# An attention and mixture-of-experts block on one core: GpSimd's indirect transfers held to two in flight, with four edits around them

## The chip, the cores and the metric

The kernel runs on one core of a Trainium2 chip. The metric is the device time of one execution in microseconds, median of the runs.

## The reference

`x` has two sequences of 1024 rows of 256 numbers. Each row is normalised (mean and variance over 256, no weights) to `xn`, and two branches are added to `x`:

```python
xn = layernorm(x)
x  = x + attn(xn) + ffn(xn)

# attn: the rows regrouped into 16-number tokens, qkv = tok @ qkv_w;
# windows of 8 tokens, softmax(q*scale @ k^T) @ v, plus a depthwise convolution of v;
# projection, a layer norm over 16, added to tok, transposed back

# ffn
comb = gate(xn)            # sigmoid scores, 6 of 16 experts for each row
for e in range(16):        # 256 -> 176 -> 256
    out += comb[:, e:e+1] * ((silu(xn @ gate_proj[e].T) * (xn @ up_proj[e].T)) @ down_proj[e].T)
out += (silu(xn @ shared_gate_w.T) * (xn @ shared_up_w.T)) @ shared_down_w.T   # 256 -> 352 -> 256
```

## The kernel before

The 2048 rows lie as 16 chunks of 128 rows (a chunk is one row for each partition). The kernel has these stages.

**Normalising, routing, shared experts.** Rows are loaded and normalised into `xrow`. VectorE works out the routing in small steps (`ROUTE_PLAN` says how many of them stand behind each unit), while TensorE does the shared experts in 12 units (3 weight tiles by 4 blocks of 512 rows) through `gate_up(u)` and `down(u)`. After the third unit of a block VectorE adds the block's sum from `ps_y` to `yacc` (`y_sum`), and TensorE's next `down` that writes `ps_y` waits for it. Some jobs of the attention's qkv product (`late_jobs`) stand between the units. SP's queue writes zeros over the whole table `xs_dram` (15 MB), then loads the weights of 14 experts in one transfer (8.5 MB) and the rest later.

**Scatter.** Every row goes to 6 experts. The 96 pairs of a chunk and a choice are 96 indirect transfers on GpSimd's queue (L504), each of 128 rows of 1088 bytes, which write the rows to `xs_dram`, sorted by expert. They go out in bursts of 6 (`BURST`): ahead of each burst but the first of a group GpSimd waits until all that came before has landed. Three groups end at transfers 30, 54 and 96.

**Tile loop.** `xs_dram` is 111 tiles of 128 rows, each of one expert. SP loads tile `t` into `xg`, a ring of 7, seven tiles ahead of the loop (`load_tile`); tile 0 waits for the first scatter group, tile 15 for the second and tile 39 for the third. TensorE transposes the tile (`columns`), multiplies by gate and up weights (`gate_up_tile`), transposes the product (`middle`) and multiplies by the down weights two tiles later (`down_tile`). ACT copies the transposed tile (L622), does the silu (L630), copies the transposed product (L635) and the result to `y_s` (L646), a ring of 4, which SP's queue stores to `y_dram` (`store_tile`). VectorE does one product for each tile (L1371, behind `gate_s`). SP's queue is in order: in iteration `t` the load of tile `t + 7` stands ahead of the store of tile `t - 2`.

**Attention in the loop.** VectorE does the attention in 164 steps of about 1.2 us, `AHEAD` of them before the loop and about 1.8 behind each tile. Four times it hands a block of scores to ACT for the exponentials (L565), which need another table than the silu. The first block's exponentials stand in ACT's queue among the qkv copies ahead of the loop (`EXP_BEHIND`), the others in iterations 22, 45 and 68 (`EXP_AT`).

**Gather.** When the first 69 tiles are stored, GpSimd starts 96 indirect transfers back (L521 for 90, L530 for the last 6), each of 128 rows of 1 KB from `y_dram` into `gat`. Three of them (three chunks, one choice) make a fetch; 30 fetches go through a ring of 3 buffers, so fetch `n` waits only until VectorE has added fetch `n - 3` to `yacc` (`add_results`, L1430). Fetches from chunk 9, 12 and 15 on also wait for tiles 87, 105 and 111. VectorE's 30 additions stand in its queue at the tiles that `ADD_AT` lists, and behind the loop. The last chunk's 6 transfers are added one at a time (`last_column`), and then the last rows go out.

Of the kernel before, what the change touches and what calls it, by code (L numbers as in the profile page):

```python
# [13 lines left out]
B = 2  # L14
# [33 lines left out]
BURST = 6  # L48
# [3 lines left out]
AHEAD = 18  # L52
# [7 lines left out]
READY = {0: 0, MARKS[0] * TOP - NE + 1: 1, MARKS[1] * TOP - NE + 1: 2}  # L60
SENT = ((0, MARKS[0]), (MARKS[0], MARKS[1]), (MARKS[1], TOK))
# [24 lines left out]
HEADS_PLAN = {9: 2, 10: 2, 11: 2}  # L86
# [24 lines left out]
for _n in range(24):  # L111
    ADD_AT.setdefault(75 + 3 * _n // 2, []).append(_n)
# [13 lines left out]
def late_jobs(s):  # L126


    n = FIRST_JOBS + 2 * s
    return [i for i in (n, n + 1) if FIRST_JOBS <= i < EARLY_JOBS]  # L130
# [28 lines left out]
def build(nc, x, wall, wexp, consts, out):  # L159
    ctx = ExitStack()  # L160
    with ctx:
# [105 lines left out]
        sent = [sem(f"sent{i}") for i in range(len(SENT))]  # L267
        xg_in = [sem(f"xg_in{i}") for i in range(RING)]
        put = [sem(f"put{i}") for i in range(YRING)]
        got = [sem(f"got{i}") for i in range(BACK_RING)]  # L270
        added = sem("added")
        got_last = [sem(f"got_last{k}") for k in range(TOP)]
# [94 lines left out]
        @block.sync  # L367
        def _(sp):
            for n in range(len(XCHUNKS)):
                load_x(sp, n, 0)  # L370
                if n == 0:
                    sp.dma_start(raw[:, 0, :], wall[0]).then_inc(raw_in[0], 16)
                if n == 1:
                    sp.dma_start(cst[:, :], consts).then_inc(cst_in, 16)
            for m in (1, 2):
                sp.dma_start(raw[:, m, :], wall[m]).then_inc(raw_in[m], 16)


# [12 lines left out]
            sp.wait_ge(rows_ok, 2)  # L391
            sp.wait_ge(weights_ok, 1)
            sp.wait_ge(m_ok, UNITS)
            sp.dma_start(wrec[:, TAIL * REC:], wexp[:, TAIL * REC:]).then_inc(tail_in, 16)

            sp.wait_ge(qkv_ps, QKV_JOBS - WIN)

            def load_tile(t):

                if t in READY:  # L400
                    first, last = SENT[READY[t]]
                    sp.wait_ge(sent[READY[t]], 16 * TOP * (last - first))
# [24 lines left out]
            for i in range(len(OUT_CHUNKS)):  # L427
                store_out(sp, i, 0, out_sp)
            sp.wait_ge(out_sp, 16 * 4 * len(OUT_CHUNKS))
            for i in range(YRING):  # L430
                sp.wait_ge(put[i], 16 * len(range(i, NT, YRING)))

        @block.gpsimd
        def _(pool):
# [60 lines left out]
            for g, (first, last) in enumerate(SENT):  # L495
                for c in range(first, last):
                    if c % 4 == 0:
                        pool.wait_ge(slots_ok, c // 4 + 1)
                    for k in range(TOP):
                        n = (c - first) * TOP + k  # L500
                        if n and n % BURST == 0:
                            pool.wait_ge(sent[g], 16 * n)
                        o = c * KEEP + k
                        nc.gpsimd.indirect_dma_start(xs_dram, bass.IndirectOffsetOnAxis(slot_i[:, o:o + 1], 0), xw[:, c, :], None  # L504
                                                     ).then_inc(sent[g], 16)
# [7 lines left out]
            for n, (first, k) in enumerate(FETCHES):  # L513
                if k == 0 and first in DONE:
                    stored(first)
                if n >= BACK_RING:

                    pool.wait_ge(added, n - BACK_RING + 1)
                for c in range(first, first + WIDE):
                    o, place = c * KEEP + k, (c - first) * H  # L520
                    nc.gpsimd.indirect_dma_start(gat[:, n % BACK_RING, place:place + H], None,  # L521
                                                 y_dram[0:DONE[max(d for d in DONE if d <= first)] * P, :],
                                                 bass.IndirectOffsetOnAxis(slot_i[:, o:o + 1], 0)).then_inc(got[n % BACK_RING], 16)
            stored(LAST)
            for k in range(TOP):
                if k % WIDE == 0:

                    pool.wait_ge(added, len(FETCHES) - BACK_RING + 1 + k // WIDE)
                o, place = LAST * KEEP + k, k % WIDE * H
                nc.gpsimd.indirect_dma_start(gat[:, k // WIDE, place:place + H], None, y_dram,  # L530
                                             bass.IndirectOffsetOnAxis(slot_i[:, o:o + 1], 0)).then_inc(got_last[k], 16)

        @block.scalar
        def _(act):
# [65 lines left out]
            for u in range(UNITS):  # L600
                for n in late_jobs(u - 2)[:1]:
                    qkv_store(n)
                silu(u)
                if u:
                    hi(u - 1)
                for n in range(FIRST_JOBS) if u == 1 else late_jobs(u - 2)[1:]:
# [12 lines left out]
            def columns(t):  # L619

                act.wait_ge(xt_ps, t + 1)
# [10 lines left out]
            def middle(t):  # L632

                act.wait_ge(it_ps, t + 1)
                nc.scalar.activation(interT[:, t % 2, :], ps_y[0:HALF, t % 2 * 2 * H + H:(t % 2 + 1) * 2 * H], ACT.Copy).then_inc(it_sb, 1)  # L635

            def result(t):

                act.wait_ge(yt_ps, t + 1)
# [8 lines left out]
            def late_step(t):  # L648
                for b, piece in ATTX_AT.get(t, ()):

                    bt, br = divmod(b, 2)
                    if (b, piece) == (0, 0):

                        act.wait_ge(xn_out, 16 * 8)
                        for g, (first, last) in enumerate(SENT):
                            act.wait_ge(sent[g], 16 * TOP * (last - first))
# [33 lines left out]
            for t in range(NT + 2):  # L690
                if t >= 2:
# [15 lines left out]
        def _(pe):  # L707
# [79 lines left out]
            def gate_up(u, between):  # L787
# [6 lines left out]
                for a, (ps, done) in enumerate(((guA[u % 2], g_ps), (guB[u % 2], u_ps))):  # L794
# [6 lines left out]
                    if a == 0:  # L801
                        for n in late_jobs(between)[:1]:
                            qkv_job(n)
# [32 lines left out]
            for s in range(UNITS):  # L836
# [3 lines left out]
                for n in late_jobs(s)[1:]:  # L840
# [85 lines left out]
            pe.wait_ge(w_in, 16)  # L926
# [21 lines left out]
        def _(dve):  # L948
# [424 lines left out]

            Zt = Z.rearrange("p (t c) -> p t c", c=C)
# [46 lines left out]
            def add_results(n):  # L1421
# [3 lines left out]
                dve.wait_ge(got[n % BACK_RING], 16 * WIDE * (n // BACK_RING + 1))  # L1425
# [7 lines left out]
            def last_column():  # L1433
# [3 lines left out]
                for k in range(TOP):  # L1437
                    row_in = gat[:, k // WIDE, k % WIDE * H:k % WIDE * H + H]
                    dve.wait_ge(got_last[k], 16)
# [33 lines left out]
            for t in range(NT):  # L1473
                if t % 4 == 0:
                    group = sets[t // 4 % 2]
                    nc.vector.load(group, e_row[0:1, t:t + 4])
                    held = [nc.vector.snap(r, min_val=H, max_val=H + NE - 1) for r in group]
                middle(t, held[t % 4])
                if t == WEIGHTS_AT:
# [10 lines left out]
            for _ in late:  # L1490
                pass
# [6 lines left out]
EXP_BEHIND = 28  # L1498
EXP_AT = {next(t for t in range(NT) if quota_until(t) >= sum(WINDOW_OPS[:b]) + 17 - AHEAD): b for b in range(1, 2 * B)}

# [44 lines left out]
```

## Time and profile before

| | us |
|---|---|
| median of 3 runs | 506.95 (506.14 to 508.78) |
| the profiled execution, its own time | 504.45 |
| span of the profiled execution | 502.7 |
| PE (TensorE) busy | 418.2 |
| DVE (VectorE) busy | 354.6 |
| POOL (GpSimd) busy | 230.0 |
| ACT (ScalarE) busy | 229.3 |

The span is the time from the first to the last instruction. Views of the profile give for each instruction its start and duration, and how long its engine sat idle before it and what ended that idle time. For a transfer they give the time from issue to landing. GpSimd counts as busy while it makes the descriptors of an indirect transfer, not while the transfer runs.

### The profile page before, as it was taken

The page shows a single profiled execution, that of the slowest core. Times are in us where ns is not written, and L with a number is a line of the kernel's source. Part 1 is how long each engine was busy: PE and PEld are TensorE (multiplying, and loading weights), DVE is VectorE, ACT ScalarE, POOL GpSimd, SP SyncE. Part 2 cuts the span into 40 slices and gives each one's busy share as a digit, 9 for nine tenths or more (in the row PEclk, how much of TensorE's full clock was granted, in tenths as well). Part 3 has the DMA queues.
Part 4 walks back from the last instruction along what each step waited for, and adds up shares of the span by engine and source line. Part 5 has one row for each costly group of instructions (what it writes and reads, how often), then busy time and mean ns, then how long its engine had stood idle before and what let it go on. Part 6 is the DMA issues. An engine that isn't in the chain of part 4 may idle for free.

```text
span 502.7 us, 7203 instructions
## 1 busy us (share of the span) xinstructions
PE 418.2 (83%) x1981; PEld 321.9 (64%) x1981; DVE 354.6 (71%) x560; ACT 229.3 (46%) x625; POOL 230.0 (46%) x223
## 2 busy tenths in 40 slices
PE   4698989957569999799698999989998999999100
PEld 4587978847447777577465677757776667767100
DVE  2627593457969999899586989987983245669922
ACT  2544334213355554555267664575546644564000
POOL 2611214566676756756100000003787766478672
PEclk9585999987869999899899999998999999999755
DMA  7999999324525655454532323323667985464743
GB/s 197 344 350 351 381 433 329 114 90 173 182 100 181 224 177 155 162 165 145 164 88 85 108 88 107 110 89 107 173 190 201 234 242 162 135 185 140 213 117 94
DMA packets 63989, 91.55 MB, mean 182 GB/s; under 512 B 8016, under 2 KB 56912, under 8 KB 63440
## 3 DMA queue, kind: packets, MB, share of 16 engines
q1 hardware_dynamic: 52176, 63.02, 41.0%
q0 software_dynamic: 9216, 25.96, 16.5%
q10 hardware_dynamic: 2560, 2.10, 1.5%
q8 instruction: 19, 0.31, 0.3%
q14 instruction: 18, 0.15, 0.1%
HBM read 43.48 MB, written 47.57 MB: 181 GB/s over the span
## 4 chain that ended last, share of the span: by engine, by line
PE 37%; POOL 26%; DMA 14%; issue 11%; DVE 7%; ACT 2%; SPq 2%; POOLq 0%; DVEq 0%; ACTq 0%
POOL xs_dram L504 18%; PE gate L863 13%; PE ps_y L886 11%; DMA xs_dram<-xrow,slot_i 9%; POOL gat L521 7%; DMA gat<-y_dram,slot_i 3%; PE ps_y L879 2%; PE up L853 2%; PE gate L798 2%; PE misc L913 2%; PE up L798 1%; SPq L349 1%; DMA yacc<-x 1%; PE misc L731 1%; DVE qkv L962 1%
## 5 line engine op out<-in xcount | busy, mean ns | idle before, releaser
L521 POOL DMA_INDIRECT gat<-y_dram,slot_i x90 | 99.6, 1107 | 145.9 <-DMA y_dram<-y_s 107.6
L863 PE MATMUL gate<-wrec,xgT 128*128 x444 | 155.0, 473 | 9.8 <-ACT xgT L622 9.8
L504 POOL DMA_INDIRECT xs_dram<-xrow,slot_i x96 | 106.0, 1104 | 67.0 <-DMA xs_dram<-xrow,slot_i 35.4
L886 PE MATMUL ps_y<-wrec,interT 88*128 x444 | 119.6, 392 | 15.6 <-ACT interT L635 15.5
L886 PEld LDWEIGHTS ps_y<-wrec,interT 88*128 88x128 f32 x444 | 81.5, 191 | 56.8 <-issue 36.2
L863 PEld LDWEIGHTS gate<-wrec,xgT 128*128 128x128 f32 x444 | 78.2, 196 | 35.4 <-issue 12.7
L646 ACT ACTIVATE y_s<-ps_y 128x256 f32<-128x256 f32 x111 | 42.6, 384 | 74.8 <-PE ps_y L886 69.4
L1371 DVE SCALAR_TENSOR_TENSOR inter_s<-gate,xg,gate_s 128x176 f32<-128x176 f32 x111 | 43.6, 394 | 46.2 <-ACT gate_s L630 42.5
L630 ACT ACTIVATE gate_s<-gate 128x176 f32<-128x176 f32 x111 | 35.2, 317 | 62.1 <-PE gate L863 61.5
L1430 DVE TENSOR_TENSOR yacc<-yacc,gat 128x768 f32<-128x768 f32 x30 | 28.6, 952 | 31.9 <-DMA gat<-y_dram,slot_i 31.6
L879 PE MATMUL ps_y<-ident,inter_s 128*88 128x128 f32 x222 | 43.2, 277 | 1.3 <-DVE inter_s L1371 1.2
L853 PE MATMUL up<-ident,xg 128*128 128x128 f32 x222 | 43.9, 279 | 0.4 <-DMA xg<-xs_dram 0.4
L635 ACT ACTIVATE interT<-ps_y 88x256 f32<-88x256 f32 x111 | 42.7, 385 | 0.2
L622 ACT ACTIVATE xgT<-up 128x256 f32<-128x256 f32 x111 | 42.0, 379 | 0.3
L853 PEld LDWEIGHTS up<-ident,xg 128*128 128x128 f32 x222 | 32.1, 145 | 13.3 <-issue 1.8
L962 DVE TENSOR_TENSOR prod<-sc,qkv 128x1024 f32<-128x1024 f32 x32 | 38.4, 1215 | 0.1
L962 DVE TENSOR_TENSOR sc<-sc,prod 128x1024 f32<-128x1024 f32 x28 | 34.0, 1216 | 0.2
L962 DVE TENSOR_TENSOR prod<-qkv 128x1024 f32<-128x1024 f32 x28 | 33.7, 1217 | 0.1
L962 DVE TENSOR_TENSOR qkv<-qkv,prod 128x1024 f32<-128x1024 f32 (+1 forms) x28 | 33.0, 1178 | 0.1
L879 PEld LDWEIGHTS ps_y<-ident,inter_s 128*88 128x88 f32 x222 | 25.9, 124 | 2.5 <-DVE inter_s L1371 2.0
L559 ACT ACTIVATE qkv<-misc 128x192 f32<-128x192 f32 x44 | 16.5, 437 | 18.3 <-PE misc L760 18.3
L821 PE MATMUL ps_y<-w_hi,in_hi 128*128 128x256 f32 x48 | 15.4, 322 | 10.4 <-DVE yacc L1247 6.0
(192 smaller groups left out, 587.6 us busy)
## 6 DMA issues: line engine op xcount, KB each, us to landing
xs_dram<-zrow SPq DMA_DIRECT2D x1, 15096.0 KB, 51.5
xg<-xs_dram SPq DMA_DIRECT2D x111, 136.0 KB, 2.3
y_dram<-y_s SPq DMA_DIRECT2D x111, 128.0 KB, 2.2
wrec<-wexp SPq DMA_DIRECT2D x1, 8512.0 KB, 71.6
xn_dram<-xrow SPq DMA_DIRECT2D x8, 256.0 KB, 25.4
qkv<-xn_dram SPq DMA_DIRECT2D x8, 256.0 KB, 8.1
xs_dram<-xrow,slot_i POOLq DMA_INDIRECT x96, 2.7
gat<-y_dram,slot_i POOLq DMA_INDIRECT x96, 3.4
```

What stands on the lines that cost most here:

```text
L504: nc.gpsimd.indirect_dma_start(xs_dram, bass.IndirectOffsetOnAxis(slot_i[:, o:o + 1], 0), xw[:, c, :], None).then_inc(sent[g], 16)
L521: nc.gpsimd.indirect_dma_start(gat[:, n % BACK_RING, place:place + H], None, y_dram[0:DONE[max(d for d in DONE if d <= first)] * P, :], ba ...
L622: nc.scalar.activation(xgT[:, t % 2, :], guB[t % 2][:, 0:H], ACT.Copy).then_inc(xt_sb, 1)
L630: nc.scalar.activation(gate_s[:, t % 2, :], guA[t % 2][:, 0:I], ACT.Silu).then_inc(gate_ok, 1)
L635: nc.scalar.activation(interT[:, t % 2, :], ps_y[0:HALF, t % 2 * 2 * H + H:(t % 2 + 1) * 2 * H], ACT.Copy).then_inc(it_sb, 1)
L646: nc.scalar.activation(y_s[:, t % YRING, :], ps_y[:, t % 2 * 2 * H:t % 2 * 2 * H + H], ACT.Copy).then_inc(y_sb, 1)
L853: last = nc.tensor.transpose(guB[t % 2][:, k * P:(k + 1) * P], xg[:, t % RING, k * P:(k + 1) * P], ident[:, :])
L863: last = nc.tensor.matmul(guA[t % 2][:, 0:2 * I], xgT[:, t % 2, k * P:(k + 1) * P], wrec[:, bass.ds(record + k * 2 * I, 2 * I)], start=(k ...
L879: last = nc.tensor.transpose(ps_y[0:HALF, o:o + P], inter_s[:, t % 2, k * HALF:(k + 1) * HALF], ident[:, :])
L886: last = nc.tensor.matmul(ps_y[:, t % 2 * 2 * H:t % 2 * 2 * H + H], interT[:, t % 2, k * P:(k + 1) * P], wrec[0:HALF, bass.ds(record + KT ...
L962: do(nc.vector.tensor_tensor(o, a, b, op))
L1371: nc.vector.scalar_tensor_tensor(inter_s[:, t % 2, :], guA[t % 2][:, I:2 * I], xg[:, t % RING, bass.ds(weight, 1)], gate_s[:, t % 2, :], A ...
```

## The change

Six edits:

1. **Two in flight.** The bursts of 6 are gone. Scatter `n` waits for scatter `n - 2` to have landed, and so does each gather with the gather two before it, beside the waits it had. The semaphores alternate between two lanes (`FLIGHT = 2`), and everyone who waits for transfers waits on both lanes (`landed`).
2. **Four ahead.** SP loads tiles 4 ahead of the loop in place of 7 (`LEAD = 4`). The ring stays at 7.
3. **Copies around the exponentials.** `EXP_AT` now holds all four blocks, in iterations 1, 23, 46 and 69, and none stands ahead of the loop. In such an iteration ACT does the exponentials straight behind `gate(t)`, and VectorE does `columns(t + 2)`, `result(t - 2)` and `middle(t - 1)`, and in the next iteration `middle(t)`. `AHEAD` falls from 18 to 16.
4. **Shared results sooner.** `y_sum` of a block stands at the end of unit 3, 6 and 9 and no longer in unit 4, 7 and 10, and the early qkv jobs are spread in another way (`late_jobs`).
5. **Weights by expert.** The transfer of 8.5 MB becomes 14 of 0.6 MB.
6. **Additions.** 19 of the 30 additions stand in the loop, from tile 76 on, 1.8 tiles apart (24, from tile 75, 1.5 apart before). Two stand between the steps of the last normalisation.

```diff
-BURST = 6
+LEAD = 4
+FLIGHT = 2
-AHEAD = 18
+AHEAD = 16
...
-HEADS_PLAN = {9: 2, 10: 2, 11: 2}
+HEADS_PLAN = {7: 2, 8: 2, 9: 1, 11: 2}
...
-for _n in range(24):
-    ADD_AT.setdefault(75 + 3 * _n // 2, []).append(_n)
+for _n in range(19):
+    ADD_AT.setdefault(76 + 9 * _n // 5, []).append(_n)
...
+        def landed(engine, lanes, n):
+            for i, lane in enumerate(lanes):
+                if len(range(i, n, FLIGHT)):
+                    engine.wait_ge(lane, 16 * len(range(i, n, FLIGHT)))
...
-            sp.dma_start(wrec[:, 0:TAIL * REC], wexp[:, 0:TAIL * REC]).then_inc(w_in, 16)
+            for e in range(TAIL):
+                sp.dma_start(wrec[:, e * REC:(e + 1) * REC], wexp[:, e * REC:(e + 1) * REC]).then_inc(w_in, 16)
...
-            for t in range(RING):
+            for t in range(LEAD):
                 load_tile(t)
             for t in range(NT + 2):
-                if t + RING < NT:
-                    load_tile(t + RING)
+                if t + LEAD < NT:
+                    load_tile(t + LEAD)
...
-                        if n and n % BURST == 0:
-                            pool.wait_ge(sent[g], 16 * n)
...
+                if n >= FLIGHT:
+                    pool.wait_ge(sent[n % FLIGHT], 16 * (n // FLIGHT))
...
-                for c in range(first, first + WIDE):
-                    o, place = c * KEEP + k, (c - first) * H
+                for i in range(WIDE):
+                    c, m = first + i, WIDE * n + i
+                    if m >= FLIGHT:
+                        pool.wait_ge(got[m % FLIGHT], 16 * (m // FLIGHT))
...
-                if n == EXP_BEHIND:
-                    exponentials(0)
...
             for t in range(NT + 2):
-                if t >= 2:
+                if t >= 2 and t - 1 not in EXP_AT and t - 2 not in EXP_AT:
                     middle(t - 2)
                 if t < NT:
                     gate(t)
-                if t >= 2:
-                    result(t - 2)
-                if t + 2 < NT:
-                    columns(t + 2)
                 if t in EXP_AT:
                     exponentials(EXP_AT[t])
+                else:
+                    if t >= 2:
+                        result(t - 2)
+                    if t + 2 < NT:
+                        columns(t + 2)
...
-                if u % SHARED == 1 and u > 1:
-                    y_sum(u // SHARED - 1)
...
+                if u % SHARED == 0 and u > 0:
+                    y_sum(u // SHARED - 1)
...
+                if t - 1 in EXP_AT:
+                    tile_middle(t - 1)
                 middle(t, held[t % 4])
+                if t in EXP_AT:
+                    tile_columns(t + 2)
+                    if t >= 2:
+                        tile_result(t - 2)
+                    tile_middle(t - 1)
...
-            for _ in late:
-                pass
+            for i, _ in enumerate(late):
+                if i % 2:
+                    add_results(sums.value())
```

The new functions are copies of ACT's on VectorE:

```python
            def tile_columns(t):
                dve.wait_ge(xt_sb, t)
                dve.wait_ge(xt_ps, t + 1)
                nc.vector.tensor_copy(xgT[:, t % 2, :], guB[t % 2][:, 0:H]).then_inc(xt_sb, 1)

            def tile_middle(t):
                if t:
                    dve.wait_ge(it_sb, t)
                dve.wait_ge(it_ps, t + 1)
                nc.vector.tensor_copy(interT[:, t % 2, :], ps_y[0:HALF, t % 2 * 2 * H + H:(t % 2 + 1) * 2 * H]).then_inc(it_sb, 1)
```

## Rows read from the trace of the kernel before

**Rows 1.** The page: the chain that ended last, shares of the span by line.

```profile
POOL xs_dram L504 18%; PE gate L863 13%; PE ps_y L886 11%; DMA xs_dram<-xrow,slot_i 9%; POOL gat L521 7%; DMA gat<-y_dram,slot_i 3%; PE ps_y L879 2%; PE up L853 2%; PE gate L798 2%; PE misc L913 2%; PE up L798 1%; SPq L349 1%; DMA yacc<-x 1%; PE misc L731 1%; DVE qkv L962 1%
```

**Rows 2.** Waits: engine, line, awaited; us in total, times, longest.

```profile
POOL xs_dram L504 <- DMA xs_dram<-xrow,slot_i: 35.4, 13, 8.2
...
POOL gat L521 <- DVE yacc L1430: 13.3, 6, 4.3
...
PE gate L863 <- ACT xgT L622: 9.8, 1, 9.8
```

**Rows 3.** Timeline of POOL, scatters: start, duration, idle before, releaser.

```profile
75.20 1.21 POOL L504 DMA_INDIRECT xs_dram<-xrow,slot_i  x1 [6.62 <-DVE slot_i L1202]
...
81.78 0.96 POOL L504 DMA_INDIRECT xs_dram<-xrow,slot_i  x1 [0.30 <-issue]
90.97 0.96 POOL L504 DMA_INDIRECT xs_dram<-xrow,slot_i  x1 [8.23 <-DMA xs_dram<-xrow,slot_i]
...
240.63 0.96 POOL L504 DMA_INDIRECT xs_dram<-xrow,slot_i  x1 [0.31 <-issue]
```

**Rows 4.** Transfers: 66 to 75 (packets, MB), then scatters 75-90, 90-125, 125-170 (median us to landing).

```profile
q1 hardware_dynamic: 112, 3.81, 98.5%
...
xs_dram<-xrow,slot_i POOLq DMA_INDIRECT x6, 7.8
...
xs_dram<-xrow,slot_i POOLq DMA_INDIRECT x23, 2.5
...
xs_dram<-xrow,slot_i POOLq DMA_INDIRECT x29, 2.8
```

**Rows 5.** Timelines of SP and ACT around tile 39.

```profile
229.01 0.43 SPq L411 DMA_DIRECT2D y_dram<-y_s  x1
243.21 0.32 SPq L406 DMA_DIRECT2D xg<-xs_dram  x1
...
253.78 0.32 ACT L630 ACTIVATE gate_s<-gate 128x176 f32<-128x176 f32 x1 [0.23 <-PE gate L863]
```

**Rows 6.** Busy time of L1371 in two windows: one instruction for each tile.

```profile
140.00:240.00 100.00, 14.04 (x36) 0.94 0.52 164
260.00:340.00 80.00, 10.72 (x28) 1.00 0.32 96
```

**Rows 7.** Transfers of the page: tile loads, KB, median us to landing.

```profile
xg<-xs_dram SPq DMA_DIRECT2D x111, 136.0 KB, 2.3
```

**Rows 8.** Timeline of ACT, the silus around the third block's exponentials.

```profile
270.24 0.32 ACT L630 ACTIVATE gate_s<-gate 128x176 f32<-128x176 f32 x1
...
276.02 0.32 ACT L630 ACTIVATE gate_s<-gate 128x176 f32<-128x176 f32 x1
```

**Rows 9.** Groups of VectorE, kept apart by shape: a copy out of PSUM.

```profile
L1046 DVE COPY prod<-misc 128x256 f32<-128x256 f32 x1 | 0.4, 415 | 0.0
```

**Rows 10.** Gathers, median us to landing: 346-380, 346-425, 425-495, and the one at 438.08.

```profile
gat<-y_dram,slot_i POOLq DMA_INDIRECT x22, 3.4
...
gat<-y_dram,slot_i POOLq DMA_INDIRECT x51, 3.9
...
gat<-y_dram,slot_i POOLq DMA_INDIRECT x45, 3.0
...
gat<-y_dram,slot_i POOLq DMA_INDIRECT x1, 3.0
```

**Rows 11.** Timelines of POOL and VectorE: three gathers, the last addition.

```profile
346.47 0.98 POOL L521 DMA_INDIRECT gat<-y_dram,slot_i  x1 [104.88 <-DMA y_dram<-y_s]
...
438.08 0.94 POOL L521 DMA_INDIRECT gat<-y_dram,slot_i  x1 [4.27 <-DVE yacc L1430]
...
493.62 0.95 POOL L530 DMA_INDIRECT gat<-y_dram,slot_i  x1 [0.30 <-issue]
...
496.51 0.42 DVE L1444 TENSOR_TENSOR yacc<-yacc,gat 128x256 f32<-128x256 f32 x1 [0.42 <-DMA gat<-y_dram,slot_i]
```

More of the change, by code:

```diff
@@ L126, in late_jobs @@
 def late_jobs(s):
-    n = FIRST_JOBS + 2 * s
-    return [i for i in (n, n + 1) if FIRST_JOBS <= i < EARLY_JOBS]
+    if s not in range(5):
+        return (), (), ()
+    n = FIRST_JOBS + (0, 2, 4, 7, 10)[s]
+    return ((n,), (), (n + 1,)) if s < 2 else ((n,), (n + 1,), (n + 2,))
 def on_vector(n):
@@ L266, in build @@
         raw_in = [sem(f"raw_in{i}") for i in range(SHARED)]
-        sent = [sem(f"sent{i}") for i in range(len(SENT))]
+        sent = [sem(f"sent{i}") for i in range(FLIGHT)]
         xg_in = [sem(f"xg_in{i}") for i in range(RING)]
         put = [sem(f"put{i}") for i in range(YRING)]
-        got = [sem(f"got{i}") for i in range(BACK_RING)]
+        got = [sem(f"got{i}") for i in range(FLIGHT)]
         added = sem("added")
-        got_last = [sem(f"got_last{k}") for k in range(TOP)]
         masks, zeros, gen, stat = sem("masks"), sem("zeros"), sem("gen"), sem("stat")
@@ L400, in load_tile @@
                 if t in READY:
-                    first, last = SENT[READY[t]]
-                    sp.wait_ge(sent[READY[t]], 16 * TOP * (last - first))
+                    landed(sp, sent, READY[t])
                 if t >= RING:
@@ L494, in _ @@
             pool.wait_ge(weights_ok, 1)
[L495 to L500, printed above, removed]
-                        if n and n % BURST == 0:
-                            pool.wait_ge(sent[g], 16 * n)
-                        o = c * KEEP + k
-                        nc.gpsimd.indirect_dma_start(xs_dram, bass.IndirectOffsetOnAxis(slot_i[:, o:o + 1], 0), xw[:, c, :], None
-                                                     ).then_inc(sent[g], 16)
+            for n in range(TOK * TOP):
+                c, k = divmod(n, TOP)
+                if n % (4 * TOP) == 0:
+                    pool.wait_ge(slots_ok, c // 4 + 1)
+                if n >= FLIGHT:
+                    pool.wait_ge(sent[n % FLIGHT], 16 * (n // FLIGHT))
+                o = c * KEEP + k
+                nc.gpsimd.indirect_dma_start(xs_dram, bass.IndirectOffsetOnAxis(slot_i[:, o:o + 1], 0), xw[:, c, :], None
+                                             ).then_inc(sent[n % FLIGHT], 16)
             def stored(c):
@@ L600, in _ @@
             for u in range(UNITS):
-                for n in late_jobs(u - 2)[:1]:
+                first, second, last = late_jobs(u - 2)
+                for n in first:
                     qkv_store(n)
+                if u == UNITS - 1:
+                    hi(u - 1)
                 silu(u)
-                if u:
+                if 0 < u < UNITS - 1:
                     hi(u - 1)
-                for n in range(FIRST_JOBS) if u == 1 else late_jobs(u - 2)[1:]:
+                for n in range(FIRST_JOBS) if u == 1 else second + last:
                     qkv_store(n)
@@ L615, in _ @@
                     qkv_store(n)
-                if n == EXP_BEHIND:
-                    exponentials(0)
             def columns(t):
+                if t - 3 in EXP_AT:
+                    act.wait_ge(xt_sb, t)
                 act.wait_ge(xt_ps, t + 1)
@@ L637, in result @@
             def result(t):
+                if t + 1 in EXP_AT:
+                    act.wait_ge(y_sb, t)
                 act.wait_ge(yt_ps, t + 1)
@@ L654, in late_step @@
                         act.wait_ge(xn_out, 16 * 8)
-                        for g, (first, last) in enumerate(SENT):
-                            act.wait_ge(sent[g], 16 * TOP * (last - first))
+                        landed(act, sent, TOK * TOP)
                     act.wait_ge(att_ok, b + 1)
@@ L800, in gate_up @@
                     last.then_inc(done, 1)
-                    if a == 0:
-                        for n in late_jobs(between)[:1]:
-                            qkv_job(n)
+                    for n in late_jobs(between)[a]:
+                        qkv_job(n)
             def down(u):
@@ L839, in _ @@
                 down(s)
-                for n in late_jobs(s)[1:]:
+                for n in late_jobs(s)[2]:
                     qkv_job(n)
@@ L925, in _ @@
             columns(1)
-            pe.wait_ge(w_in, 16)
+            pe.wait_ge(w_in, 16 * TAIL)
             pe.wait_ge(tail_in, 16)
@@ L1372, in middle, with tile_result @@
                                                gate_s[:, t % 2, :], ALU.mult, ALU.mult).then_inc(mid_ok, 1)
+            def tile_columns(t):
[7 more added lines that the diff above has]
+                nc.vector.tensor_copy(interT[:, t % 2, :], ps_y[0:HALF, t % 2 * 2 * H + H:(t % 2 + 1) * 2 * H]).then_inc(it_sb, 1)
+            def tile_result(t):
+                if t:
+                    dve.wait_ge(y_sb, t)
+                dve.wait_ge(yt_ps, t + 1)
+                if t >= YRING:
+                    dve.wait_ge(put[t % YRING], 16 * (t // YRING))
+                nc.vector.tensor_copy(y_s[:, t % YRING, :], ps_y[:, t % 2 * 2 * H:t % 2 * 2 * H + H]).then_inc(y_sb, 1)
             Zt = Z.rearrange("p (t c) -> p t c", c=C)
@@ L1424, in add_results @@
                 acc = yacc[:, first * H:(first + WIDE) * H]
-                dve.wait_ge(got[n % BACK_RING], 16 * WIDE * (n // BACK_RING + 1))
+                landed(dve, got, WIDE * (n + 1))
                 if sums.value():
@@ L1438, in last_column @@
                     row_in = gat[:, k // WIDE, k % WIDE * H:k % WIDE * H + H]
-                    dve.wait_ge(got_last[k], 16)
+                    landed(dve, got, WIDE * len(FETCHES) + k + 1)
                     if k + 1 < TOP:
@@ L1494, in _ @@
             last_column()
-EXP_BEHIND = 28
-EXP_AT = {next(t for t in range(NT) if quota_until(t) >= sum(WINDOW_OPS[:b]) + 17 - AHEAD): b for b in range(1, 2 * B)}
+EXP_AT = {next(t for t in range(NT) if t and quota_until(t) >= sum(WINDOW_OPS[:b]) + 17 - AHEAD): b for b in range(2 * B)}
 def kernel(**inputs):
```

12 lines of the change are left out of this document (8 added, 4 removed).

## The prediction

> **What bounds the kernel now.** I read the chain that ended last first [rows 1]. Its two largest kinds that are no arithmetic are GpSimd's: the scatters with their landings (18% and 9%) and the gathers with theirs (7% and 3%). The rest is mostly TensorE in the tile loop. Next came the timelines of GpSimd, SP and ACT, and they cut the span into four parts, each with one bound:
>
> - 0 to 75.2: routing, up to the first scatter [rows 3].
> - 75.2 to 243.2: the scatters. The last is issued at 240.63 [rows 3], and SP, which has issued nothing since 229.01, issues the load of tile 39 at 243.21 [rows 5]. The tile loop runs beside this, with 36 tiles by 240 [rows 6].
> - 243.2 to 346.5: tiles 39 to 68. Tile 39's silu comes at 253.8 [rows 5], and the first gather at 346.47, released by the store of tile 68 [rows 11].
> - 346.5 to 502.7: 96 gathers, the last issued at 493.62, the last addition at 496.51, then 6.2 us of stores and end [rows 11]. GpSimd waits only 13.3 us of it for VectorE's additions [rows 2].
>
> The reader should see that GpSimd's queue is the bound in the second and the fourth part, together 324 us, though GpSimd is idle for over half of the span. So what the first edit does to the pace of indirect transfers decides.
>
> **The pace with two in flight.** Back to back GpSimd starts one transfer each 1.26 us (six starts from 75.20 to 81.78 take 6.58, and the first of them is long; elsewhere 0.96 plus 0.30) [rows 3]. With two in flight, transfer n starts when n - 2 has landed, plus some 0.3 us for the wait. If a landing takes L after issue, the pace is (L + 0.3)/2. It stays at 1.26 only for L below 2.2, and no median of any window is that small: scatters take 7.8, then 2.5, then 2.8 [rows 4], gathers 3.4 in the loop, 3.9 with the burst of reloads around 390, and 3.0 late [rows 10].
>
> Is L itself made long by what is in flight? Over the whole stretch a gather starts each 147/96 = 1.53 us [rows 11], so 3.4/1.53, a little over two, are in flight on average now, and two will not be a much quieter neighbourhood. The gather at 438.08 came behind a pause of 4.27 us [rows 11], longer than any landing around it, and took 3.0 all the same [rows 10], the median of its stretch. So I take L as it is. The bounds are the shortest windows (2.5 for a scatter, 2.7 as my estimate for a gather from the same difference to 3.0) and the longest (3.9).
>
> By the Trainium skill ("DMA: Bandwidth & Descriptors", Anatomy of one DMA) a transfer from GpSimd has about 2.0 us of fixed cost plus its bytes at 436 GB/s, whatever else is in flight. That makes 2.3 us for 128 KB, and with the 0.95 us of making the descriptors an estimate of 3.25, so a pace of 1.78. The rows' 3.4 and 3.0 lie on both sides of it. By the page alone the 96 gathers would take 170 us, 9 less than my sum.
>
> **Scatters.** The first six take 15.8 us now (75.20 to 90.97), because each needs 7.8 to land while the weights load in packets of 34 KB (3.81 MB in 112) [rows 4]. Edit 5 makes these packets a seventh as long, so fewer bytes stand in front of a scatter's rows. I take 12 us for the first six. At the later L of 2.5 it would be 9; at 7.8 it would be 24 with two in flight, which is the price if the shorter packets don't help. For the other 90 I use the waits behind bursts: 35.4 less the first 8.2 is 27.2 over 12 waits [rows 2], 2.27 us each behind a transfer of about 1.05, so a cycle of 3.3 for two transfers and 1.65 each. That gives 75.2 + 12 + 90 x 1.65 = 236 for the last landing, against 243.2. The bounds: at L = 2.5 (pace 1.4) 213, at 3.6 (pace 1.95) 263.
>
> The same page (Queues, rings and completion order) says that an engine of the transfer hardware alternates between queues packet by packet. By that rule the 7.8 us should fall with edit 5, and the 7.8 against 2.5 us agrees.
>
> **Tiles up to 68.** The loop itself can start sooner. TensorE loses 9.8 us at its first tile to ACT, which stands at the first block's exponentials [rows 2], and edit 3 takes them away. Edit 4 takes some waits for `y_sum` too. But this gain ends at tile 39. The first 30 scatters land by 75.2 + 12 + 24 x 1.65 = 127, the first silu can come 5 us later at 132, and at 2.7 a tile (36 in at most 100 us [rows 6]) tile 39's comes at 237, while the last scatter allows it only at 242 (below). So what edits 3 and 4 save ahead of tile 39 is waited away there; they would show if the scatters were done before 231.
>
> Edit 2 does count. Now SP stands at the load of tile 39 seven tiles ahead, and the stores of tiles 30 on stand behind it. `y_s` fills, ACT stops, and tile 39's silu comes 10.6 us after its load is issued [rows 5]. Four ahead, only three tiles fewer are held, and the loop gets to tile 38. Tile 39 then needs the issue (0.3), the load (2.3 [rows 7]) and some 3 us of transposes, copy and product: 242, so 12 us sooner than 253.8. The shorter lead costs nothing elsewhere: a load issued four ahead has three tiles, 8 us, to land in 2.3.
>
> Exponentials: two blocks lie between tiles 39 and 68. Around the third block the silus are 5.78 apart [rows 8], against 2.86 at the usual pace (28 in 80 us [rows 6]), so 2.9 are lost, some of which the ring lets the loop catch up; I take 2 to 3 for either block. With VectorE's copies ACT still does the exponentials and both table loads between two silus, by the trace's gaps some 4 us. VectorE pays four copies of 0.415 [rows 9] and some waits on TensorE for each. I count 3.5 us saved for both, with bounds 0 and 6. The first gather is then at 346.5 - 12 - 3.5 = 331.
>
> **Gathers.** 54 of them read the first 69 tiles, most of them beside the loop: at L = 3.4 the pace is 1.85 and they take 100, at the median 3.9 of the whole stretch 2.1 and 113. The burst of reloads around 390 is met by either, so I take 110. The other 42 go at L = 3.0, pace 1.65: 69 us. Together 179 us where the present kernel needs 150 (346.5 to 496.5). VectorE's additions and GpSimd's 13.3 us of waits for them [rows 2] are hidden under this: a fetch takes 5.5 us and an addition comes each 1.8 tiles, 4.9 us, so VectorE will wait for gathers, and the loop with it, but nothing on the path waits for the loop any more. The reordered additions therefore cost and bring nothing.
>
> The sum is 331 + 179 + 6 = 516 for the span against 502.7, 2.65% more. The profiled execution's own time was 504.45 and the median 506.95; 506.95 x 1.0265 = 520.
>
> **The rivals.**
>
> - *A (this forecast):* landings keep their length, the gathers lose more than tiles 39 to 68 gain. Span 505 to 530.
> - *B, faster:* with fewer in flight each lands sooner, because its own neighbours made it slow. For it: L rises with traffic, 2.5 in the quiet stretch, 3.4 in the loop. Against it: the gather behind the pause. With gathers at 2.9 (pace 1.6) and scatters at 2.6 (1.45) the scatters end at 218, the loop's own pace sets the first gather, 5 us sooner at 326, and the end is 326 + 154 + 6 = 486, so 490 for the median. It turns at a gather pace of (502.7 - 6 - 331)/96 = 1.73, which is L = 3.15. The page's sentence (Latency and other measured facts) that a lighter load of the memory makes the fixed cost smaller speaks for this one; no row here shows by how much.
> - *C, slower still:* GpSimd always waits for the later of two uneven lanes, and the long landings set the pace: 2.1 for all gathers and 1.85 for the scatters. Then the scatters end at 254, the first gather comes at 349, and the end is 349 + 201 + 6 = 556; half way between A and this is 536.
> - *D, no change:* gathers at the turning pace, 1.7 to 1.75, and the time comes out within a few us of before.
>
> **How the numbers follow.** A 0.54, B 0.24, C 0.14, D 0.08. The forecast is A's 520. Leaving out the fastest part of B and the slower half of C gives 494 to 538; A alone is 509 to 535. About 0.5% is what a measurement of this kernel can tell from no change. A and C are slower: 0.68. B is faster: 0.24. D is the same: 0.08.
>
> **What would show it.** The median time between starts of gathers: 1.85 in the loop and 1.65 behind it, by A. GpSimd's idle time before L521 should be put down to its own transfers and no longer to "issue". The last scatter lands at 236, and SP's gap before tile 39's load shrinks to under 6 us. Tile 39's silu comes about 6 us after that load, and the first gather at 331. The two silus around an exponential are 4 us apart, not 5.8. The prediction is wrong if gathers land in under 3.1 us on average, or if the first gather comes before 320.

## The result, and the profile after

| | before | after |
|---|---|---|
| median of 10 runs, us | 505.18 (501.97 to 509.3) | 553.71 (549.54 to 557.11) |
| span of the profiled execution | 502.7 | 548.1 |
| its own time | 504.45 | 550.1 |

The ratio is 1.095, with a 95% interval of 1.090 to 1.100. I had forecast 520 (ratio 1.0265) and a range of 494 to 538. The kernel did become slower, for the reason that I gave, but by more than three times as much.

The chain that ended last, shares of the span, by engine and by line (`L514` are the scatters, `L534` the gathers), of the kernel after:

```profile
DMA 50%; PE 22%; POOL 11%; issue 9%; DVE 4%; SPq 1%; ACT 1%; POOLq 0%; DVEq 0%; ACTq 0%
DMA xs_dram<-xrow,slot_i 25%; DMA gat<-y_dram,slot_i 24%; PE gate L886 7%; PE ps_y L909 6%; POOL xs_dram L514 5%; POOL gat L534 5%; PE up L876 1%; PE gate L822 1%; PE ps_y L902 1%; SPq L359 1%; PE up L822 1%; PE misc L755 1%; DMA yacc<-x 1%; PE misc L784 1%; PE ps_y L844 1%
```

The reader should see that 49% of the span is now spent on landings of GpSimd's own transfers, where it was 12% [rows 1]. The same shows in the waits of the kernel after (us in total, times, longest):

```profile
POOL gat L534 <- DMA gat<-y_dram,slot_i: 57.4, 55, 5.2
POOL xs_dram L514 <- DMA xs_dram<-xrow,slot_i: 57.1, 63, 4.7
```

and the additions, for which GpSimd waited 13.3 us before [rows 2], are gone from its list. The four marks of the timeline, with the same instructions of before in [rows 3] and [rows 11]; first and last scatter, then first, 55th and last gather, of the kernel after:

```profile
72.01 1.21 POOL L514 DMA_INDIRECT xs_dram<-xrow,slot_i  x1 [5.95 <-DVE slot_i L1225]
...
251.34 0.95 POOL L514 DMA_INDIRECT xs_dram<-xrow,slot_i  x1 [0.49 <-DMA xs_dram<-xrow,slot_i]
...
349.82 1.72 POOL L534 DMA_INDIRECT gat<-y_dram,slot_i  x1 [97.52 <-DMA y_dram<-y_s]
...
464.36 1.12 POOL L534 DMA_INDIRECT gat<-y_dram,slot_i  x1 [0.50 <-issue]
...
538.84 1.07 POOL L545 DMA_INDIRECT gat<-y_dram,slot_i  x1 [0.82 <-DMA gat<-y_dram,slot_i]
```

The last scatter was to land at 236 and lands near 254, the first gather was to come at 331 and comes at 349.8, and the gathers take 192 us to the last addition at 541.7 where I had 179. The first gather is 19 late and the gathers are 13 too long, and together these are the 32 us between 516 and 548.

What lies between the last landing and the first gather came within a microsecond of the forecast in all, 96 us against 95, but not in its parts. The issue of tile 39's load by SP's queue, and ACT's silu of tile 39 (the 40th of the 111 silus, as the one of [rows 5] is), of the kernel after:

```profile
253.85 0.32 SPq L417 DMA_DIRECT2D xg<-xs_dram  x1
...
262.29 0.32 ACT L649 ACTIVATE gate_s<-gate 128x176 f32<-128x176 f32 x1 [0.23 <-PE gate L886]
```

That is 8.4 us, where it was 10.6 [rows 5] and I had 6. From this silu to the first gather are 87.5 us, where I had 89. Before the load SP had issued nothing since 240.25, so this gap is 13.6 us and did not shrink to under 6, as the forecast's list of signs had it. The silus around the third block's exponentials on ACT:

```profile
281.52 0.32 ACT L649 ACTIVATE gate_s<-gate 128x176 f32<-128x176 f32 x1 [0.70 <-PE gate L886]
281.86 1.28 ACT L580 ACT_TABLE_LOAD   x1
283.15 1.06 ACT L580 ACTIVATE sc<-sc 128x1024 f32<-128x1024 f32 x1
284.23 1.28 ACT L649 ACT_TABLE_LOAD   x1
285.52 0.32 ACT L649 ACTIVATE gate_s<-gate 128x176 f32<-128x176 f32 x1
```

They are 4.0 us apart, as forecast, against 5.78 [rows 8].

### The profile page after: what moved, and what is told of

It is laid out like the page before. It is cut to its first block, busy times and chain, and to the rows that moved or that the text cites. A ratio compares the mean times of both kernels' runs of the same rounds, so it can differ in the third digit from the quotient of the medians.

```text
span 548.1 us, 7278 instructions
## 1 busy us (share of the span) xinstructions
PE 422.7 (77%) x1981; PEld 323.5 (59%) x1981; DVE 359.2 (66%) x575; ACT 225.7 (41%) x610; POOL 246.8 (45%) x223
## 4 chain that ended last, share of the span: by engine, by line
DMA 50%; PE 22%; POOL 11%; issue 9%; DVE 4%; SPq 1%; ACT 1%; POOLq 0%; DVEq 0%; ACTq 0%
DMA xs_dram<-xrow,slot_i 25%; DMA gat<-y_dram,slot_i 24%; PE gate L886 7%; PE ps_y L909 6%; POOL xs_dram L514 5%; POOL gat L534 5%; PE up L876 1%; PE gate L822 1%; PE ps_y L902 1%; SPq L359 1%; PE up L822 1%; PE misc L755 1%; DMA yacc<-x 1%; PE misc L784 1%; PE ps_y L844 1%
## 5 line engine op out<-in xcount | busy, mean ns | idle before, releaser
L534 POOL DMA_INDIRECT gat<-y_dram,slot_i x90 | 108.4, 1204 | 168.9 <-DMA y_dram<-y_s 97.5
L514 POOL DMA_INDIRECT xs_dram<-xrow,slot_i x96 | 113.3, 1181 | 72.9 <-DMA xs_dram<-xrow,slot_i 57.1
L909 PEld LDWEIGHTS ps_y<-wrec,interT 88*128 88x128 f32 x444 | 83.0, 194 | 49.2 <-issue 28.3
L669 ACT ACTIVATE y_s<-ps_y 128x256 f32<-128x256 f32 x108 | 41.4, 383 | 67.7 <-PE ps_y L909 66.5
L876 PE MATMUL up<-ident,xg 128*128 128x128 f32 x222 | 44.5, 282 | 20.1 <-DMA xg<-xs_dram 20.1
L641 ACT ACTIVATE xgT<-up 128x256 f32<-128x256 f32 x107 | 40.5, 379 | 21.8 <-PE up L876 21.6
L656 ACT ACTIVATE interT<-ps_y 88x256 f32<-88x256 f32 x103 | 39.8, 386 | 0.6 <-PE ps_y L902 0.3
L482 POOL TENSOR_TENSOR in_lo<-sil,in_hi 128x512 fp32r<-128x512 f32 x4 | 5.2, 1312 | 34.4 <-ACT in_hi L596 34.4
```

Of the source, the lines that this page charges most:

```text
L641: nc.scalar.activation(xgT[:, t % 2, :], guB[t % 2][:, 0:H], ACT.Copy).then_inc(xt_sb, 1)
L669: nc.scalar.activation(y_s[:, t % YRING, :], ps_y[:, t % 2 * 2 * H:t % 2 * 2 * H + H], ACT.Copy).then_inc(y_sb, 1)
L876: last = nc.tensor.transpose(guB[t % 2][:, k * P:(k + 1) * P], xg[:, t % RING, k * P:(k + 1) * P], ident[:, :])
L909: last = nc.tensor.matmul(ps_y[:, t % 2 * 2 * H:t % 2 * 2 * H + H], interT[:, t % 2, k * P:(k + 1) * P], wrec[0:HALF, bass.ds(record + KT ...
```

## The experiments

The runs below vary how many transfers are in flight. Each ratio is to the kernel before as it ran beside that experiment (medians of 503.1 to 504.8). The constant `FLIGHT` is split in two, `FLIGHT` for scatters and `BACK` for gathers, and the waits and lanes use them. "Gathers" is the time from the first to the last start.

| run | in flight: scatters, gathers | other | ratio (95%) | last scatter starts | first gather | gathers |
|---|---|---|---|---|---|---|
| before (profile) | bursts of 6, ring of 9 | | 1 | 240.6 | 346.5 | 147.2 |
| after (profile) | 2, 2 | | 1.095 (1.090 to 1.100) | 251.3 | 349.8 | 189.0 |
| e1 | 6, 6 | | 1.016 (1.009 to 1.023) | 208.8 | 326.7 | 175.0 |
| e2 | 6, 2 | | 1.050 (1.041 to 1.059) | 207.9 | 326.2 | 189.2 |
| e3 | 2, 6 | | 1.063 (1.055 to 1.070) | 250.6 | 349.4 | 174.2 |
| e4 | 2, 2 | kernel before with edit 1 alone | 1.109 (1.101 to 1.118) | 249.0 | 355.8 | 188.4 |
| e5 | 6, 6 | old additions | 0.989 (0.984 to 0.993) | 208.0 | 326.4 | 158.8 |
| e6 | 6, 6 | seven ahead | 0.994 (0.991 to 0.997) | 208.3 | 326.6 | 162.0 |
| e7 | 6, 6 | old additions, seven ahead | 0.976 (0.970 to 0.981) | 208.4 | 328.3 | 149.1 |
| e8 | 2, 2 | one weight transfer | 1.097 (1.091 to 1.103) | 249.7 | 347.8 | 188.6 |
| e9 | 6, 6 | kernel before, window of six | 0.976 (0.969 to 0.983) | 210.4 | 334.9 | 146.7 |
| e10 | 3, 3 | old additions, seven ahead | 0.977 (0.969 to 0.986) | 223.1 | 327.7 | 154.9 |
| e11 | 2, 2 | old additions, seven ahead | 1.099 (1.090 to 1.109) | 251.8 | 355.2 | 191.0 |
| e12 | 1, 1 | old additions, seven ahead | one run, 814.38 us | 369.3 | 472.4 | 331.0 |

### The limit of two against the other edits: e1 to e4

```diff
-FLIGHT = 2
+FLIGHT, BACK = 6, 6      # e1; 6, 2 in e2; 2, 6 in e3
```

and e4 is the kernel before with edit 1 alone:

```diff
-BURST = 6
+FLIGHT = 2
...
-                        if n and n % BURST == 0:
-                            pool.wait_ge(sent[g], 16 * n)
+                if n >= FLIGHT:
+                    pool.wait_ge(sent[n % FLIGHT], 16 * (n // FLIGHT))
```

> The kernel after with six in flight in place of two, for scatters and gathers alike; edits 2 to 6 stay. Theory 1 (the limit of two in flight is the whole loss): the scatters go at GpSimd's own pace of 1.4 to 1.5 us and the last lands before 225, the loop's own pace then sets the first gather at about 328, and the gathers take 145 to 150 at a pace near 1.5: span 475 to 485, ratio to the kernel before 0.94 to 0.97. Theory 2 (edits 2 to 6 cost much of it themselves, by the shorter lead, the copies on VectorE or the later additions): the ratio stays above 1.02.

> The kernel after with six scatters in flight and still two gathers. Theory 1: first gather at about 328 as in the run with six for both, the gathers take the 192 us of the kernel after, span near 526, ratio 1.04 to 1.05. Theory 2: no more than 5 us below the kernel after, ratio above 1.08.

> The kernel after with two scatters in flight and six gathers. Theory 1: first gather at 350 as in the kernel after, gathers in 145 to 150, span near 504, ratio 1.00 to 1.01. Theory 2: ratio above 1.05.

> The kernel before with edit 1 alone: two in flight, and nothing else changed. Theory 1: the last scatter lands at 255 or later, the first gather comes at about 360, since the lead of seven and the exponentials ahead of the loop are back, and the gathers take 190: span 550 to 565, ratio 1.09 to 1.12, that is all of the loss of the change and a little more. Theory 2: ratio below 1.05, because the loss comes from edits 2 to 6.

e4 and e2 came as theory 1 has it, but for e4's last scatter, which landed by 251.5 and not at 255 or later. The limit alone makes the kernel before 10.9% slower, at least as much as the whole change does, so the five other edits (the title counts four) give back about 1% under it at most (1.109 against 1.095, with intervals that nearly touch): the first gather comes 6 us sooner with them. With six scatters in flight they are over 43 us sooner, but the first gather comes only 23 us sooner, at the 327 that the loop's own pace allows.

e1 and e3 missed: both ratios lie some 5% above the range of theory 1, e1 between the two theories and e3 on the side of theory 2. The gathers took 175 us in place of 150 with six in flight. The waits of e1 on GpSimd, 326 to 505, say why:

```profile
POOL gat L534 <- DVE yacc L1476: 34.9, 11, 9.6
...
POOL gat L534 <- DMA gat<-y_dram,slot_i: 7.8, 8, 3.0
```

GpSimd now waits little for its transfers and mostly for VectorE's additions, 34.9 us against 13.3 before [rows 2]. And TensorE waited for a tile in the same run:

```profile
PE up L876 <- DMA xg<-xs_dram: 7.9, 2, 7.4
```

Theory 2, in which edits 2 to 6 cost something themselves, is therefore right in part, and hidden as long as the limit of two sets the pace.

### Which of the other edits holds the gathers: e5 to e7

```diff
-for _n in range(19):
-    ADD_AT.setdefault(76 + 9 * _n // 5, []).append(_n)
+for _n in range(24):                                     # e5, e7
+    ADD_AT.setdefault(75 + 3 * _n // 2, []).append(_n)
...
-LEAD = 4
+LEAD = 7                                                 # e6, e7
```

> Six in flight for both, and the additions of the kernel before (24 in the loop from tile 75 on, 1.5 tiles apart). With six in flight and edit 6 GpSimd waited 34.9 us for VectorE's additions. Theory P (their positions cause these waits): they fall under 15 us, the gathers take 150 to 160 us from a first gather at 327, span 484 to 494, ratio 0.96 to 0.98. Theory Q (the late tile loads behind the reloads at tile 87 stall VectorE's queue and GpSimd with it): the waits stay above 25 us and the ratio above 1.00.

> Six in flight for both, edit 6 kept, tiles loaded seven ahead again. Theory Q: TensorE's wait of 7.4 us for a tile around 390 goes away, GpSimd's longest wait for an addition (9.6) falls under 4, span 498 to 503, ratio 0.985 to 1.00. Theory P: less than 4 us gained, ratio above 1.005. The scatters are over before the loop comes near tile 39, so seven ahead holds up no stores: first gather at 327 by both.

> Six in flight, additions of the kernel before and seven ahead: both suspects removed. By P and Q together: gathers at GpSimd's own pace of 1.5, some 148 us behind a first gather at 327, span 480 to 486, ratio 0.95 to 0.97, the fastest of all kernels so far. If a third cause holds the gathers, it stays above 0.98.

Both theories hold in part. GpSimd's waits for additions, in e5, in e6 and in e7:

```profile
POOL gat L534 <- DVE yacc L1476: 18.6, 7, 6.4
```

```profile
POOL gat L534 <- DVE yacc L1476: 24.5, 9, 4.8
```

```profile
POOL gat L534 <- DVE yacc L1476: 10.0, 7, 4.2
```

The old positions of the additions are worth 2.7% (1.016 to 0.989), the lead of seven 2.2% (1.016 to 0.994), both together 4.0%. The mechanism of the lead: SP's queue issues the reloads of the normalised rows (`qkv<-xn_dram` in the trace, 8 transfers of 256 KB) in iterations 87 and 88, and the loads of the next tiles stand behind them. In e5 the first load behind them took 12.1 us to land, where the median load takes 2.5, and four ahead is not enough to cover that. TensorE's stall (7.4 us in e1, 6.3 in e5) is absent with seven ahead (e6, e7). VectorE's additions stand behind its products for the tiles, so a late tile makes them late.

e7's expectation of 480 to 486 for the span was near (487.0), its ratio of 0.976 a little above the 0.95 to 0.97 expected. e5 missed by both theories (waits of 18.6 and not under 15, ratio 0.989), and e6 came as theory Q has it but for its longest wait, 4.8 and not under 4.

### The first six scatters: e8

```diff
-            for e in range(TAIL):
-                sp.dma_start(wrec[:, e * REC:(e + 1) * REC], wexp[:, e * REC:(e + 1) * REC]).then_inc(w_in, 16)
+            sp.dma_start(wrec[:, 0:TAIL * REC], wexp[:, 0:TAIL * REC]).then_inc(w_in, 16)
```

> The kernel after without edit 5: one transfer for the weights of 14 experts. My prediction said that the shorter packets make the first six scatters land sooner (12 us in place of 24); in the kernel after they took 20.5 us. If the packets matter, the first six take 25 us or more here and the time is 4 us or more above the kernel after (ratio above 1.10); if only the bytes that are queued matter, the first six stay at 19 to 22 us and the ratio at 1.09 to 1.10.

The first scatters of e8:

```profile
72.35 1.21 POOL L513 DMA_INDIRECT xs_dram<-xrow,slot_i  x1 [5.96 <-DVE slot_i L1224]
73.86 0.97 POOL L513 DMA_INDIRECT xs_dram<-xrow,slot_i  x1 [0.30 <-issue]
81.06 0.96 POOL L513 DMA_INDIRECT xs_dram<-xrow,slot_i  x1 [6.24 <-DMA xs_dram<-xrow,slot_i]
...
91.22 0.96 POOL L513 DMA_INDIRECT xs_dram<-xrow,slot_i  x1 [0.40 <-DMA xs_dram<-xrow,slot_i]
```

and of the kernel after, with the weights in 14 transfers:

```profile
73.52 0.97 POOL L514 DMA_INDIRECT xs_dram<-xrow,slot_i  x1 [0.30 <-issue]
78.12 0.96 POOL L514 DMA_INDIRECT xs_dram<-xrow,slot_i  x1 [3.64 <-DMA xs_dram<-xrow,slot_i]
...
92.53 0.96 POOL L514 DMA_INDIRECT xs_dram<-xrow,slot_i  x1 [3.86 <-DMA xs_dram<-xrow,slot_i]
```

A single landing is shorter with the short packets at first (the third scatter starts 6.1 us after the first, not 8.7), but the six take 20.5 us against 18.9, and both end at about the same moment, 91 to 92.5. Other runs with two in flight say the same: the six take 17.9 (e3) and 19.1 us (e11) with 14 transfers, and 20.1 (e4) with one. What holds them is that the DMA engines are full until then, and not how the weights are cut. It isn't the weights alone that fill them. The last of the 14 has landed at 83.7 us (the single transfer of e8 at 82.3), but SP's queue also writes the normalised rows to `xn_dram`, 8 transfers of 256 KB, and the last two of them land at 90.9 and 93.3. The prediction left them out. In the kernel after the DMA engines are 98% busy from 84 to 88 us, 81% from 88 to 92 and 24% from 92 to 96. The whole time doesn't tell edit 5 from its absence.

### The window alone, and how many it takes: e9 to e12

e9 is e4 with `FLIGHT = 6`; e10 to e12 are e7 with three, two and one in flight.

> The kernel before with a window of six in flight (each transfer waits for the one six before it) in place of bursts of six scatters and of the gathers' ring; nothing else changed, so edits 2 to 6 are absent. If the window alone carries the gain of the fastest kernel so far (ratio 0.976): last scatter lands near 211, first gather at 328 to 332, ratio 0.97 to 0.98. If edits 3 and 4 (exponentials and shared results) carry a part, the first tile waits for the first exponentials again, the first gather comes at 338 to 342, and the ratio is 0.99 to 1.00.

> Three in flight, with the additions of the kernel before and seven ahead. By a pace of (L + 0.35)/F with L of 3.5: 1.28, less than GpSimd's own 1.42 for scatters and 1.5 for gathers, so it should cost little against six: ratio 0.975 to 0.99. If uneven landings hold GpSimd in turn (each waits for one transfer and not for the mean), it lies half way to two in flight, above 1.01.

> Two in flight, with the additions of the kernel before and seven ahead: edits 1, 3, 4 and 5. Under the limit of two GpSimd's own transfers set the pace, so the additions and the lead are worth nothing there by my prediction: ratio 1.09 to 1.10, gathers 190 us. The seven tiles of lead may hold the stores back at tile 39 again, up to 10 us more. If lead and additions cost here what they cost with six in flight (4%), the ratio is 1.05 to 1.06.

> One transfer in flight, with the additions of the kernel before and seven ahead; one look for the time from issue to landing. If landings are as long alone as beside a neighbour, a gather takes 3.1 to 3.4 us on average and the pace is 3.5 to 3.75: gathers 335 to 355 us, span near 870. If neighbours make them long, they take 2.7 or less on average, the pace is 3.0 and the gathers take under 295 us.

The window of six in the kernel before (e9) gives the same 2.4% as e7 does with edits 3, 4 and 5 added (interval 1.7 to 3.1%: clear of no change, but not of 2%). These edits do save time ahead of the first gather, 328.3 against 334.9, which lies between the two expectations of e9, but e7's gathers take 2.4 us longer, and the ratios can't be told apart. What the window saves is the waits behind the bursts of scatters, 35.4 us [rows 2], of which 5.1 are left; it does nothing for the gathers (146.7 us against 147.2). The last scatter starts 30 us sooner and the first gather comes 12 us sooner. Of the versions faster than both kernels, e9 is the smallest edit: it changes only what a scatter or a gather waits for.

Three in flight can't be told from six (e10). Two are not (e11), and there the additions and the lead change nothing that can be told (1.099 against 1.095), as I had said. The seven ahead cost what edit 2 had won at tile 39: first gather at 355.2, not 349.8.

Transfers of the page (count, median us from issue to landing) with one in flight, e12:

```profile
xs_dram<-xrow,slot_i POOLq DMA_INDIRECT x96, 2.5
gat<-y_dram,slot_i POOLq DMA_INDIRECT x96, 2.8
```

with two, the kernel after:

```profile
xs_dram<-xrow,slot_i POOLq DMA_INDIRECT x96, 3.0
gat<-y_dram,slot_i POOLq DMA_INDIRECT x96, 3.1
```

and with six, e7:

```profile
xs_dram<-xrow,slot_i POOLq DMA_INDIRECT x96, 3.0
gat<-y_dram,slot_i POOLq DMA_INDIRECT x96, 3.3
```

By these medians a neighbour makes a landing 0.3 to 0.5 us longer, and five make a gather no more than 0.2 longer still. The means of the gathers grow more: 3.06 alone, 3.39 with two and 4.00 with six (64 landings known of 96). Most of that comes from the time of the reloads: without the gathers issued while these run, the means are 2.98, 3.24 and 3.31. So outside the reloads landings are nearly of one length, and the pace follows from how many are allowed. With one in flight a gather starts each 331.0/95 = 3.48 us, with two each 1.99, with three each 1.63 and with six each 1.57, where GpSimd's own issue and its waits for additions (10.0 us) are the bound. e12 lay between its two expectations (335 to 355 us by fixed landings, under 295 by neighbours): 331.

## Why the prediction was wrong

**Right.** What bounds the kernel, the mechanism and the sign. Landings keep their length outside the reloads, so two in flight cost more than tiles 39 to 68 gain. e4 shows edit 1 as the whole loss, and e12 shows that a lone transfer still needs 2.5 and 2.8 us. That the gains of edits 3 and 4 ahead of tile 39 are waited away under the limit is shown: from e4 to e11 the first silu comes 11 us sooner (149.9, 138.6), but tile 39's does not (263.1, 266.3). With the scatters done by 213, as in e9 and e7, some of it stays: the first silu comes 10.0 us sooner, tile 39's 4.3 and the first gather 6.6.

**Right by some luck.** The step from the last landing to the first gather: 95 us forecast, 96 measured. The lead of four is worth less than I had: tile 39's silu comes 8.4 us behind its load and not 6 (it is 12.0 in e11, with a lead of seven). The rest of the loop made up for it with 87.5 us in place of 89. The exponentials' term agrees: from tile 39's silu to the first gather are 92.8 us in e4 and 88.9 in e11, 3.8 saved where I had 3.5.

**The step that failed is the pace with two in flight,** (L + 0.3)/2 with the L that I gave it, in three places. The mechanism held, and its size was too small: 20.5 us for the first six scatters, 161 for the others and 192 for the gathers, where the sum has 12, 149 and 179. The first scatter started 3.2 us sooner than in the sum, which hides some of it.

*The first six scatters:* 12 us in the sum, 20.5 measured. I took edit 5 for a help. e8 shows that it is none for the six together; the right row was the 7.8 us itself [rows 4], and I had named its price of 24 and not used it.

*The other 90:* 1.65 each in the sum, (251.34 - 92.53)/89 = 1.78 measured, 12 us in all. The landing itself was right: it is 3.04 on average, which gives (3.04 + 0.27)/2 = 1.66. What the sum lacked is GpSimd's own issue. I went through the scatters of the kernel after whose landing the trace gives singly (44 behind the first six) and compared each landing with the start of the scatter two later. In 25 of them GpSimd was waiting and started 0.27 us behind the landing. In the other 19 the transfer had landed while GpSimd was still making the descriptors of the one between, and that took 1.5 us on average and up to 2.3, where an issue takes 1.18 on average over all 96. From a start to the next but one are 3.58 us on average, 3.04 of landing and 0.54 of rest. My formula holds only if the issue between always fits within the landing.

*The gathers:* 179 in the sum, 192 measured. The first 54 took 114.5 (349.82 to 464.36) against 110. The other 42 took 77.4 against 69, so 1.84 each and not 1.65. The median time between starts, which the prediction named as a sign, is 1.92 in the first 54 and 1.80 in the others, where it had 1.85 and 1.65. Five of the late ones, the kernel after:

```profile
511.64 1.15 POOL L534 DMA_INDIRECT gat<-y_dram,slot_i  x1 [0.30 <-issue]
513.43 0.95 POOL L534 DMA_INDIRECT gat<-y_dram,slot_i  x1 [0.64 <-DMA gat<-y_dram,slot_i]
515.33 0.94 POOL L534 DMA_INDIRECT gat<-y_dram,slot_i  x1 [0.95 <-DMA gat<-y_dram,slot_i]
516.58 1.40 POOL L534 DMA_INDIRECT gat<-y_dram,slot_i  x1 [0.31 <-issue]
518.39 0.94 POOL L534 DMA_INDIRECT gat<-y_dram,slot_i  x1 [0.42 <-DMA gat<-y_dram,slot_i]
```

From one start to the next but one are 3.69, 3.15 and 3.06 us. Each transfer waits for one particular transfer, and when that one has landed it still waits until GpSimd is free: 516.58 comes 0.31 us behind the end of the issue before it, with nothing awaited but "issue". Gone through in the same way (88 gathers behind the first six), a cycle has 3.97 us: 3.38 of landing on average, where the median of 3.1 hides the long ones, and 0.6 more. In 34 of the 88 the issue between was the last to end; in the other 54 the start came 0.44 us behind the landing and not 0.3. e12, where there is no issue between, has the same 0.44: 3.47 us from start to start, 3.04 of landing. For the last 42 GpSimd's issue is the smaller part of the miss. Their cycle is 3.64 where I had 3.3; 0.09 of that is the landing (3.09 and not 3.0), 0.16 the start behind it (0.46 and not 0.3) and 0.09 the issue between.

This is near to what rival C said, "GpSimd always waits for the later of two uneven lanes", except that what comes last is often GpSimd's own issue. C's 254 for the last scatter and 349 for the first gather are the measured ones to a microsecond, though it had the gathers too long at 201. I gave it 0.14. Its mechanism belonged in the sum, though its 254 rests on 12 us for the first six and 1.85 for the others, and 20.5 and 1.78 gave the same.

**Wrong, but hidden.** I wrote that the shorter lead costs nothing elsewhere and that the additions cost and bring nothing. Nothing that can be told speaks against either under the limit (e11), and for the additions the prediction gives the limit as the reason. With six in flight the additions cost 2.7% and the lead 2.2%. For the lead I had set 8 us of cover against a load of 2.3 us and forgotten the reloads of 8 x 256 KB ahead of it in SP's queue.

By the Trainium skill ("DMA: Bandwidth & Descriptors", Anatomy of one DMA) the fixed cost of a transfer is nearly constant and grows with nothing. The medians agree nearly: 2.8 us alone (e12), 3.1 and 3.3 beside others. The estimate of 3.25 us that I had made from the page is above the lone gather and inside the rest, but only with the 0.95 us of issue that I had added from a row: the page's own 2.3 us lies below every gather of e12, of which the shortest took 2.6. The pace of 1.78 that the estimate gave is nearer to the 1.82 measured for the last 42 gathers than my 1.65.

## What to carry to other kernels

When each transfer must wait for the one k before it, its pace is no better than the mean from issue to landing, plus 0.3 to 0.45 us, over k. With k = 2 it is worse (1.99 us for the gathers, not (3.38 + 0.44)/2 = 1.91), because the issue of the one between is often the last to end; use means, and add the issue's spread or go start by start. Here two in flight were too few for landings of 3 us and an issue of 1.25, three were enough, and for the scatters a sliding window of six beat bursts of six (0.976) because nobody waits for a whole burst. And an edit that a slow queue hides can still be a loss: try each with the queue's limit lifted.

## What the runs showed of the hardware

With GpSimd unhindered a scatter still takes it more than its shortest 1.26 us from start to start. In e7 the 90 behind the first six go at 1.42 each, (208.39 - 81.88)/89: the shortest issue is 0.96, but they take 1.10 on average and up to 2.1. Cutting a transfer of 8.5 MB in 14, with packets a seventh of 34 KB, let a scatter beside it land sooner (the second one took 5.8 us in the kernel after and 8.7 in e8) but did not free the DMA engines sooner: the weights were there at 83.7 us, and at 82.3 in one piece.
